# Key copies moved to ScalarE, token pairs turned together, and a new order for the sixteen units of a windowed transformer stack

## The diff under test

The key copy into kT moves from VectorE to ScalarE. From the second pair on, the two token tiles of a pair are turned into one bank, copied and split together. The two sine products of q or k become one instruction over all 512 elements. The root writes its last reciprocal into one column (times a constant column of 0.25) instead of four equal ones that are then added. The late normalisation of the second sequence is cut into five steps that stand between the root steps of unit 0. Each engine's list is written out for all sixteen units, in another order; the loops are gone.

```diff
 def root_step(dve, work, rn, i):
...
     if i == 2:
-        return dve.tensor_reduce(work[:, :, 3], work[:, :, 0:2], AX.X, ALU.mult)
+        return dve.tensor_reduce(work[:, :, 5], work[:, :, 0:2], AX.X, ALU.mult)
     if i == 3:
-        return dve.reciprocal(work[:, :, 3], work[:, :, 3])
+        return dve.reciprocal(work[:, :, 5], work[:, :, 5])
     if i == 4:
-        return dve.tensor_reduce(work[:, :, 2], work[:, :, 0:4:3], AX.X, ALU.add)
+        return dve.tensor_reduce(work[:, :, 2], work[:, :, 0:6:5], AX.X, ALU.add)
     if i == 5:
-        return dve.tensor_reduce(work[:, :, 7], work[:, :, 1:3], AX.X, ALU.mult)
+        return dve.tensor_reduce(work[:, :, 6], work[:, :, 1:4], AX.X, ALU.mult)
     if i == 6:
-        return dve.reciprocal(work[:, :, 3:7], work[:, :, 7:8].broadcast_to([P, work.shape[1], 4]))
-    return dve.tensor_reduce(rn, work[:, :, 2:7], AX.X, ALU.add)
+        return dve.reciprocal(work[:, :, 6], work[:, :, 6])
+    return dve.tensor_reduce(rn, work[:, :, 2:7:4], AX.X, ALU.add)
...
+    def turns(n):
+        return n + 1 if n < NB else n // NB + NB
...
+            def turn_pair(m, free, at):                      # TensorE
+                pe.wait_ge(free, at)
+                if m >= M // DEPTH:
+                    pe.wait_ge(mlp_added, m - M // DEPTH + 1)
+                t = NB * m % TILES
+                for s in range(NB):
+                    ins = nc.tensor.transpose(o_ps[:, s * P:(s + 1) * P], H[:, t + s, :], ident[:])
+                ins.then_inc(x_turned, 1)
...
             def tokens_split(n):
-                pe.wait_ge(hT_split, 2 * n + 2)
+                pe.wait_ge(hT_split, 2 * turns(n))
...
+            def take_pair(m):                                # ScalarE
+                j = m % NT
+                act.wait_ge(x_turned, m + NB)
+                for rows, at in ((LO, j * P), (HI, j * P + 1)):
+                    nc.scalar.activation(hT_high[rows, :, at:at + P], o_ps[rows, 0:PAIR].rearrange("p (s t) -> p s t", s=NB),
+                                         ACT.Copy).then_inc(hT_ready, 1)
...
+            def take_keys(n):                                # now ScalarE
+                act.wait_ge(k_turned, n + 1)
+                both = kT[:, s].rearrange("p c a u k -> p c (a u k)").rearrange("p c (a k) -> p c a k", a=2)
+                nc.scalar.activation(both[:, :, :, j * W:(j + 1) * W],
+                                     k_ps[:].rearrange("p (c a k) -> p c a k", c=FPAIR, a=2), ACT.Copy)\
+                    .then_inc(kT_ready, 1)
...
-            def take_keys(n):                                # was VectorE
-                dve.wait_ge(k_turned, n + 1)
-                nc.vector.tensor_copy(both[:, :, :, j * W:(j + 1) * W],
-                                     k_ps[:].rearrange("p (c a k) -> p c a k", c=FPAIR, a=2))\
-                    .then_inc(kT_ready, 1)
+            def split_pair(m):                               # VectorE
+                j = m % NT
+                for i, (rows, at) in enumerate(((LO, j * P), (HI, j * P + 1))):
+                    dve.wait_ge(hT_ready, 2 * (m + NB) + i - 1)
+                    high, low = (h[rows, :, at:at + P] for h in (hT_high, hT_low))
+                    nc.vector.tensor_tensor(low, o_ps[rows, 0:PAIR].rearrange("p (s t) -> p s t", s=NB), high.bitcast(F32),
+                                            ALU.subtract).then_inc(hT_split, 1)
...
             def sine(n, c, source, sin, rotated, sined):
...
-                for half in range(2):
-                    a, z = half * (DH // 2), (1 - half) * (DH // 2)
-                    ins = nc.vector.tensor_tensor(
-                        to[:, :, a:a + DH // 2], of[:, :, z:z + DH // 2],
-                        layers[l].rope[:, j, 2 + c:3 + c, a:a + DH // 2].broadcast_to([P, FH, DH // 2]), ALU.mult)
+                halves = "p h (a d) -> p h a d"
+                ins = nc.vector.tensor_tensor(
+                    to.rearrange(halves, a=2), of.rearrange(halves, a=2)[:, :, ::-1],
+                    layers[l].rope[:, j, 2 + c:3 + c].rearrange(halves, a=2).broadcast_to([P, FH, 2, DH // 2]), ALU.mult)
                 ins.then_inc(sined, 1)
...
             def sine_keys(n):
+                dve.wait_ge(k_copied, n + 1)
                 dve.wait_ge(k_squared, n + 1)
```

One pair of ScalarE's list, before (a turn of the loop) and after (units 9 and 10):

```diff
-                take_queries(2 * K - 1)
-                gelu(K - 3, 0)
-                square_queries(2 * K + 1)
-                copy_queries(2 * K + 1)
-                gelu(K - 3, 1)
-                copy_keys(2 * K + 1)
-                square_keys(2 * K + 1)
-                gelu(K - 3, 2)
-                exponential(2 * K - 1, 0)
-                take_queries(2 * K)
-                exponential(2 * K - 1, 1)
-                take_mixed(2 * K - 2)
-                take_values(2 * K + 1)
-                take_tokens(2 * K + 2)
-                exponential(2 * K, 0)
-                copy_queries(2 * K + 2)
-                square_queries(2 * K + 2)
-                copy_keys(2 * K + 2)
-                take_mixed(2 * K - 1)
-                square_keys(2 * K + 2)
-                exponential(2 * K, 1)
-                affine(K - 2)
-                take_values(2 * K + 2)
-                take_tokens(2 * K + 3)
+            gelu(1, 0)
+            take_queries(7)
+            gelu(1, 1)
+            take_keys(7)
+            square_queries(9)
+            copy_queries(9)
+            copy_keys(9)
+            gelu(1, 2)
+            square_keys(9)
+            exponential(7, 0)
+            take_mixed(6)
+            take_queries(8)
+            exponential(7, 1)
+            take_pair(5)
+            take_keys(8)
+            take_values(9)
+            exponential(8, 0)
+            square_queries(10)
+            copy_queries(10)
+            copy_keys(10)
+            take_mixed(7)
+            affine(2)
+            square_keys(10)
+            exponential(8, 1)
+            take_values(10)
```

More of the change, by code:

```diff
@@ L1364, in _ @@
             move_values(4)
+            move_values(5)
             shift_tokens(2)
-            move_values(5)
             shift_tokens(3)
[L1368 to L1372, removed]
+            move_values(6)
+            shift_tokens(4)
+            move_values(7)
+            shift_tokens(5)
+            shift_tokens(6)
+            shift_tokens(7)
+            move_values(8)
+            move_values(9)
+            move_values(10)
+            shift_tokens(8)
+            move_values(11)
+            shift_tokens(9)
+            move_values(12)
+            move_values(13)
+            shift_tokens(10)
+            move_values(U - 2)
+            shift_tokens(11)
             shift_tokens(U - 4)
-            move_values(U - 2)
+            store(M - 4)
             shift_tokens(U - 3)
-            store(M - 4)
             move_values(U - 1)
@@ L1493, in _ @@
             scale_probs(3, 1)
-            cosine_keys(5)
             rotate_queries(5)
-            rotate_keys(5)
+            scale_probs(4, 0)
             scale_queries(5)
[L1498 to L1513, removed]
+            scale_probs(4, 1)
@@ new lines, in _ @@
+            cosine_queries(6)
+            cosine_keys(6)
+            rotate_queries(6)
+            rotate_keys(6)
+            scale_queries(6)
+            cosine_queries(7)
+            scale_probs(5, 0)
+            cosine_keys(7)
+            scale_probs(5, 1)
+            rotate_keys(7)
+            rotate_queries(7)
+            scale_probs(6, 0)
+            cosine_keys(8)
+            scale_queries(7)
+            scale_probs(6, 1)
+            cosine_queries(8)
+            rotate_queries(8)
@@ new lines, in _ @@
+            rotate_keys(8)
+            scale_queries(8)
+            cosine_keys(9)
+            scale_probs(7, 0)
+            rotate_keys(9)
+            scale_probs(7, 1)
+            cosine_queries(9)
+            rotate_queries(9)
+            scale_probs(8, 0)
+            scale_queries(9)
+            cosine_keys(10)
+            scale_probs(8, 1)
+            cosine_queries(10)
+            rotate_keys(10)
+            rotate_queries(10)
+            cosine_queries(11)
+            scale_queries(10)
@@ new lines, in _ @@
+            make_shift()
+            scale_probs(9, 0)
+            cosine_keys(11)
+            scale_probs(9, 1)
+            rotate_queries(11)
+            rotate_keys(11)
+            cosine_keys(12)
+            scale_queries(11)
+            scale_probs(10, 0)
+            scale_probs(10, 1)
+            cosine_queries(12)
+            rotate_queries(12)
+            rotate_keys(12)
+            add_input(4)
+            scale_queries(12)
+            cosine_queries(13)
+            cosine_keys(13)
@@ L1806, in _ @@
[L1806 to L1834, removed]
@@ new lines, in _ @@
+            project_values(6, q_sined, 7)
+            hidden(0, 0)
+            turn_probs(4, 0, pt_copied, 8)
+            turn_queries(5, v_copied, 7)
+            hidden(0, 1, h_added, 4)
```

(323 more changed lines are left out.)

547 lines of the change are left out of this document (260 added, 287 removed).

## The computation

```python
x = x + global_attention(layernorm(x))        # 16 heads of 64, 512 tokens, first stage of the kernel
x = x + stack(layernorm(x))                   # the stage that is changed, DEPTH = 2 layers:

def layer(x):
    h = shift_token(x)                        # second half of the features from the token before
    q, k, v = split(h @ wqkv)                 # 8 heads of 64
    q = l2norm(q) * q_scale; k = l2norm(k) * k_scale
    q = q * cos * scale + rotate_half(q) * sin * scale
    k = k * cos / scale + rotate_half(k) * sin / scale
    o = local_attention(q, k, v)              # windows of 64 tokens, each sees itself and the one before
    x = x + o @ wo
    h = layernorm(shift_token(x)) * g + b
    a, gate = split(h @ w1 + b1)
    return x + (a * gelu(gate)) @ w2 + b2
```

## Baseline

| quantity | value |
|---|---|
| time, median of 3 runs | 418.18 us (417.37 to 418.42) |
| profiled execution: its time, its span | 417.96 us, 415.9 us |
| span of the 8 cores | 412.6 to 415.9 us |
| busy over the span: TensorE, VectorE, ScalarE, GpSimd | 91%, 86%, 75%, 56% |

### One profiled run, no edit

One profiled execution on the slowest core, in us unless ns is written; L12 is line 12 of the kernel. 1 busy time (PEld: TensorE's weight loads), 2 busy tenths in 40 slices (PEclk: granted clock), 3 DMA queues, 4 the chain that ended last, 5 costly groups with the idle time before them and its releaser, 6 DMA issues. The chain is left out here.

```text
span 415.9 us, 9699 instructions; the slowest of 8 cores (412.6 to 415.9 us)
## 1 busy us (share of the span) xinstructions
PE 378.9 (91%) x3001; PEld 256.0 (62%) x3001; DVE 356.2 (86%) x1214; ACT 313.5 (75%) x834; POOL 232.3 (56%) x293
## 2 busy tenths in 40 slices
PE   3889999999999999997999789888989898898896
PEld 2344555555556556544477567577777777686785
DVE  3787979888888888898737899999999999999874
ACT  4679888878887778779725468769897989888842
POOL 2682343444454335545225778879777778788610
PEclk9989999999999999999899989999999999999999
DMA  7323465775566454546230100302010201101111
GB/s 192 111 59 102 101 148 138 167 152 140 140 156 164 106 137 130 130 127 154 77 102 1 40 12 2 88 2 53 3 38 15 57 12 33 33 12 30 32 29 38
DMA packets 43574, 33.94 MB, mean 82 GB/s; under 512 B 13782, under 2 KB 35972, under 8 KB 43524
## 3 DMA queue, kind: packets, MB, share of 16 engines
q1 hardware_dynamic: 39008, 24.67, 23.6%
q0 software_dynamic: 4096, 8.40, 8.7%
q10 hardware_dynamic: 420, 0.26, 0.2%
HBM read 11.28 MB, written 0.59 MB: 29 GB/s over the span
## 5 line engine op out<-in xcount | busy, mean ns | idle before, releaser
L189 POOL DMA_DIRECT2D prob<-spun x128 | 69.7, 552 | 104.7 <-DVE spun L916 102.8
L870 DVE CUSTOM_DVE_ANT_0 biased<-sc_ps,dist 128x512 f32<-128x512 f32 x128 | 84.6, 684 | 16.5 <-PE sc_ps L332 13.5
L395 PE MATMUL o_ps<-PT,V 128*64 128x512 f32 x128 | 63.1, 616 | 0.4 <-DMA prob<-spun 0.4
L395 PE MATMUL o_ps<-prob,V 128*64 128x512 f32 x128 | 63.1, 617 | 0.0
L1985 ACT ACTIVATE w_prob<-w_biased,w_negmax 128x128 f32<-128x128 f32 x128 | 49.8, 396 | 15.0 <-DVE w_negmax L2218 14.9
L651 ACT ACTIVATE spun<-biased,negmax 128x512 f32<-128x512 f32 x64 | 46.0, 720 | 10.7 <-DVE negmax L870 10.7
L1442 POOL TENSOR_TENSOR w_prob<-w_prob,w_rinv 128x512 f32<-128x512 f32 x32 | 35.4, 1107 | 21.4 <-DVE w_rinv L2227 20.7
L681 ACT ACTIVATE PT<-pt_ps 128x512 f32<-128x512 f32 x64 | 37.2, 588 | 11.9 <-PE pt_ps L356 11.8
L651 ACT ACTIVATE prob<-biased,negmax 128x512 f32<-128x512 f32 x64 | 45.7, 717 | 0.3 <-DVE negmax L870 0.2
L916 DVE STREAM_TRANSPOSE spun<-spun 128x512 f32<-128x512 f32 x64 | 41.8, 686 | 0.6 <-ACT spun L651 0.4
L356 PE MATMUL pt_ps<-ident,prob 128*128 128x128 f32 x256 | 34.8, 277 | 2.1 <-ACT prob L651 1.7
(11 more groups left out here) (227 smaller groups left out, 1058.6 us busy)
## 6 DMA issues: line engine op xcount, KB each, us to landing
prob<-spun SPq DMA_DIRECT2D x128, 64.0 KB, 3.0
prob<-spun POOLq DMA_DIRECT2D x128, 64.0 KB, 2.7
Rs<-r_rows SPq DMA_DIRECT2D x32, 128.0 KB, 3.3
w_V_even<-w_V SPq DMA_DIRECT2D x28, 128.0 KB, 2.3
r_rows<-rinvT SPq DMA_DIRECT2D x64, 1.0 KB
xnT<-in_L_ffn_wqkv_dram SPq DMA_DIRECT2D x3, 256.0 KB, 3.6
spare_third<-in_L_ffn_wqkv_dram SPq DMA_DIRECT2D x3, 256.0 KB, 3.2
l_w<-in_L_ffn_w_dram SPq DMA_DIRECT2D x2, 341.0 KB
```

Source lines behind the costliest of these rows:

```text
L189: engine.dma_start(moved[b * BLK:(b + 1) * BLK, (g + 1) % 2, :, a * P:(a + 1) * P], spun[a * BLK:(a + 1) * BLK, g % 2, :] .rearrange("r (k ...
L395: ins = nc.tensor.matmul(o_ps[ROWS[h], :], V[:, k, c:c + DH], turned_rows, start=(k == 0), stop=(k == NT - 1))
L870: nc.vector.tensor_tensor_reduce(out=biased[:, n % BIASED, :], in0=sc_ps[:, n % SC_BANKS, :], in1=dist[:, c:c + S], scale=slope(head), sca ...
```

## Timing with the edit

The edit cost 1.1% of the run time.

The changed kernel takes 422.63 us (median of 4 runs, 422.02 to 423.83) against 418.14 us (median of 4, 417.37 to 418.42). The ratio is 1.0109 with a 95% interval of 1.0085 to 1.0133. The time lies above the predicted range, on the other side of the kernel before. Each ratio is taken against the kernel before as it ran in the same session, so it counts more than the time beside it.

The account below looks back on a forecast made before the run. VectorE was taken to bound the windowed stage, then ScalarE: period from 21.3 to 20.4 or 20.8 us, 3 to 6 us over six to seven pairs, plus 1 to 2 at the start, about 6 together: 412.0 us (405.5 to 417.5).

Parts of the forecast that it names:

- VectorE bounds the stage: Windowed stack of sixteen units: VectorE, busy 19.66 of 20 us, about 20.9 us of a pair's 21.31, sets the period.
- 2.25 us less per pair: VectorE per pair: key copies 1.36, reciprocals 0.58 and splits 0.31 us leave, bringing it to about 18.5 us.
- ScalarE comes to 20.4 us per pair and becomes the limit: Windowed stage: key copies add 1.17 us per pair to ScalarE's 19.5, so the period falls to 20.4 or 20.8 us.
- Turning tokens in pairs saves 0.2 us on ScalarE and 0.31 on VectorE: Per pair of units: paired token copies save ScalarE about 0.2 us; four splits made two save VectorE 0.31.
- The start may give 1 to 2 us: Start of the windowed stage, where root steps and split stand in sequence: 1 to 2 us more gained.
- The tail stays: End of the windowed stage, a chain through the last MLPs: no change in time.
- The way to the other side: ScalarE's key copies gate the scores and TensorE waits: period about 22 us, kernel about 423 us; slower given 0.11.

## Review

### Why the prediction was wrong

The forecast was 412.0 us (405.5 to 417.5) with a chance of 0.80 for faster; the kernel took 422.63 us, 1.1% slower.

Below, the chain of waits is the sequence of work in which each piece had to end before the next could start. A bias step is VectorE's first work on a unit's scores. The middle is the time from the first bias step of unit 3 to that of unit 11, four pairs of units. The tail is the time from the first bias step of unit 11 to the end.

**Main cause.** VectorE's busy time was not what set the pace, so little was gained by taking work off it. The key copies on ScalarE lengthened the chain, and the new order of the last units then made the kernel slower. Put into the old order one after the other, the short root and sine brought the kernel to 0.993 of the time before; in the traces they saved 3.3 us. The key copies on ScalarE then cost 3.8 us and the pairs of tokens 0.2 in sum, which ended at a ratio of 1.004 (1.0 to 1.0079). The whole change, in the new order, has 1.0109 (1.0085 to 1.0133), and with only the order of its last units put back it has 1.0026 (0.9998 to 1.0054). The tail grew from 59.2 to 62.1 us by the change, and is 60.0 us with the old order of the last units. In the new list the second half of the last unit's bias stands behind an addition that waits for TensorE (395.35 us against 392.16 us for the first half); that this entry is the one that costs is a reading of the timelines.

**"VectorE bounds the stage, at 19.66 of 20 us; 2.25 us less per pair shorten the period."** This is the step that failed. What sets the period is the chain that goes round through TensorE, VectorE and ScalarE, and it is on VectorE for only about 8 of 21 us. The shortened reciprocals lie outside it: with the root and sine alone shortened VectorE was busy 0.6 us less per pair, and the middle took 84.3 instead of 84.5 us, 0.05 us per pair. The 2.25 us were also too much. The mean durations held to 0.01 us, but neighbouring instructions overlap (a key copy of 0.681 us has 0.59 of the chain), and the root's first guess took longer than before. VectorE was to come to 18.5 us per pair; it went from 20.7 to 20.3 in the changed kernel, and to 19.3 with the same operations in the old order.

**"ScalarE comes to 20.4 us per pair and becomes the limit."** In the old order the direction was right and the consequence wrong: it was taken as a new and lower bound. With the keys moved there both copies of a pair came to lie in the chain on ScalarE (0.59 and 0.48 us), where on VectorE one did, and the middle grew from 84.3 to 85.5 us. ScalarE's share of the chain there went from 22 to over 50 us, though it was busy for only 19.1 us per pair. The 20.4 was built on one window of 20 us, which scaled to a pair gave 19.5 us before; over four whole pairs it was 18.4, and 19.5 in the changed kernel. In that kernel ScalarE is not the limit: it has 6 to 9 of the middle's 87 us in the chain, and GpSimd has 22.5 where it had none.

**"Turning tokens in pairs saves 0.2 us on ScalarE and 0.31 on VectorE."** In the old order ScalarE's busy time fell by 0.2 us per pair and VectorE's didn't fall (19.2 and 19.3). It costs time: the pair's copy and splits lengthen the chain by 0.38 us where the tile that is dropped was off it. The middle grew from 85.5 to 86.8 us.

**"The start may give 1 to 2 us."** Right in kind and under-sized: up to unit 3's bias the short root and sine alone saved 3.3 us (52.3 to 49.0), and the changed kernel 2.5 (49.8).

**"The tail stays."** Wrong. It grew by 2.9 us. The forecast read the tail as a chain through the last MLPs and didn't read the new lists for the last three units, which the diff held.

**The way to the other side** was named with 423 us, which is what came. Its mechanism was ScalarE's copies in the chain, with a period of 22 us. The period came to 21.75 (87.0 over four pairs), but through GpSimd and not through ScalarE, and the tail, which it left out, grew by 2.9 us while the start gained 2.5. So part of the agreement is luck. What keeps the middle of the changed kernel at 87.0 us stays open: the same operations in the old order take 86.8 us, by a chain through ScalarE. A chance of 0.11 was too low for a change that rewrote the order of every list.

### What to carry to other kernels

A busy share of 98% is not yet a bound: when queues run in written order, follow the chain of waits through one whole period and count only the operations that stand in it. Here 0.6 us per pair taken off the engine elsewhere gave 0.05, and copies moved or merged into the chain cost 1.2 and 1.3 us over four pairs though VectorE and ScalarE together were no busier. Two kernels with the same length of a stretch need not be held by the same thing, so compare their chains before the cause of one is given to the other. For a written-out order, look at the last units by themselves, and ask of every wait which independent work stands behind it.

### What the runs showed of the hardware

VectorE's first guess of the root, a TENSOR_SCALAR on 16 or 18 columns in SBUF, took 0.15 to 0.19 us in thirteen of the sixteen units before the change (and 0.99 and 1.14 us in two). In the changed kernel ten of them took 0.27 to 1.20 us, and each of these ended 0.04 us after a running GpSimd instruction had ended:

```profile
276.13 1.28 POOL L1421 TENSOR_TENSOR w_q_cos<-w_q_raw,l_rope 128x512 f32<-128x512 f32 x1
```

```profile
276.25 1.20 DVE L1151 TENSOR_SCALAR w_root<-w_root 128x18 int32<-128x18 int32 x1
```

It began 0.12 us after GpSimd's instruction and ended at 277.45, as that one did at 277.41. The group grew from 4.5 us (10 at 0.336 and 6 at 0.190) to 8.9 (10 at 0.573 and 6 at 0.526). The page "GPSIMD Engine Reference" of the Trainium skill, section "Key points", has that GpSimd shares its SBUF interfaces with VectorE and that they contend in instructions with a two-port mode or two SBUF inputs. The trace agrees that they contend in the row above, 1.20 us against 0.15; whether this instruction ran in such a mode no run here shows. What these 4.4 us cost the kernel was not measured by a run.
